# Attention and mixture-of-experts block on eight cores: the first head's maxima laid as a row by TensorE, its placements issued first, two maxima moved behind the first scores, the routing shortened, the expert bias term in float16

## What was changed

The diff does seven things. (1) The first head's maxima are reduced to float16 columns (`mcol_first`). Four matmuls, each with one such column as its stationary operand and a float16 identity, lay them on partition 64 of bank 7, and ScalarE writes them from there straight to the row, without a DMA. (2) The placements of pair 0 are issued head by head, the five of the first head ahead, with a semaphore of their own. (3) Six maxima instead of eight stand ahead of the first scores; the seventh follows in step 0, the eighth in step 1. (4) In step 0 the scores come ahead of the projection, and steps 2 and 3 swap their use of bank 7, so that the second head's maxima are transposed in step 3. (5) The low part of step 1's exponentials is made by VectorE, not GpSimd. (6) The routing works on the exponentials, without the sum, reciprocal and product that normalised them first. (7) The routing weights are split into high and low float16 parts, stacked on 72 rows, transposed in float16 and multiplied by a float16 stack of the bias; the bias is loaded three times and split by GpSimd.

```diff
-        return [("proj", 2, "k0"), ("proj", 0, "v1"), ("rows", 0, 1), ("proj", 2, "k1"), ("proj", 2, "q"),
+        return [("proj", 2, "k0"), ("proj", 0, "v1"), ("proj", 2, "k1"), ("rows", 0, 1), ("proj", 2, "q"),
-FIRST_MAX, NATURAL_MAX = 8, 6
-NATURAL = set(range(NATURAL_MAX)) | set(range(8, 12))
-MAX_DONE = [8, 8, 9, 10, 12, 14, 15, 16]
+FIRST_MAX = 6
+NATURAL = set(range(FIRST_MAX)) | set(range(8, 12))
+MAX_DONE = [7, 8, 9, 10, 12, 14, 15, 16]
 def scores_first(g):
-    return g == 1
+    return g in (0, 1)
 def low_by_vector(g):
-    return (STEPS <= g < MAX_FASTER and g % 4 == 3) or g in (53, 55, 56, 58, 60, 61, 63)
+    return g == 1 or (STEPS <= g < MAX_FASTER and g % 4 == 3) or g in (53, 55, 56, 58, 60, 61, 63)
-ROUTING_REST, ROUTING_T, B2_TERM = (8, 35), (13, UNITS + 13), (15, UNITS + 15)
+ROUTING_REST, ROUTING_T, B2_TERM = (8, 35), (14, UNITS + 14), (16, UNITS + 16)
+HIGH_A, LOW_B, HIGH_C = 0, 32, 64
+STACK_ROWS = HIGH_C + EXPERTS
+ROUTING_STACK = HLAG + FC, 36
...
+        def row_placed(pair, h):
+            if (pair, h) == (0, 0):
+                return s_mr, 1
+            return s_row[h], 16 * (pair + h)
...
-            sp.dma_start(b2_sb[:], dram["b2"]).then_inc(s_small, 16)
+            sp.wait_ge(s_b2_clear, 1)
+            for r in (HIGH_A, LOW_B, HIGH_C):
+                sp.dma_start(b2_sb[r:r + EXPERTS, :], dram["b2"]).then_inc(s_small, 16)
...
-            place_q_high(0)
-            place_k_high(0)
-            place_q_low(0)
-            place_k_low(0)
+            for h in range(2):
+                place_q_high(0, [h])
+                place_k_high(0, [h])
+                place_q_low(0, [h])
+                place_k_low(0, [h])
...
             def rows_of_max(pair, h):
                 pe.wait_ge(s_red, 8 * pair + 4 * h + 4)
                 pe.wait_ge(*bank7_free(("rows", pair, h)))
+                if (pair, h) == (0, 0):
+                    pe.wait_ge(s_ident16, 1)
+                    for t in range(QT):
+                        ins = pe.matmul(psum[HEAD:HEAD + 1, 7, t * P:(t + 1) * P], mcol_first[:, t:t + 1], ident16[:],
+                                        start=True, stop=True)
+                    ins.then_inc(s_mt, 1)
+                    return
                 pe.transpose(psum[0:QT, 7, 0:P], mcol[:, pair % 2, h, :], ident[:]).then_inc(s_mt, 1)
             def scores(g):
-                if g == FIRST_USE[pair]:
+                if g == 0:
+                    pe.wait_ge(s_first, FIRST_HEAD)
+                if g == FIRST_USE[pair, 1 if pair == 0 else 0]:
+                    pe.wait_ge(*stacks_placed(pair))
                     pe.wait_ge(*second_stacks_placed(pair))
-                        pe.wait_ge(s_row[h], 16 * (pair + 1))
+                        pe.wait_ge(*row_placed(pair, h))
...
             def transpose_routing(a):
-                    ins = pe.transpose(psum[0:EXPERTS, 6, t * P:(t + 1) * P], rt[:, HT * a + t, :], ident[:])
+                    ins = pe.transpose(psum[0:STACK_ROWS, 6, t * P // 2:(t + 1) * P // 2].bitcast(F16),
+                                       rt_stack[:, HT * a + t, :], ident16[:])
             def b2_term(a):
                     ins = pe.matmul(psum[:, 6, t * P:(t + 1) * P], rT[:, (HT * a + t) * P:(HT * a + t + 1) * P],
-                                    b2_sb[:], start=True, stop=True)
+                                    b2_stack[:], start=True, stop=True)
...
# ScalarE, rows_of_max
+                if (pair, h) == (0, 0):
+                    nc.scalar.activation(q_max[HEAD:HEAD + 1, 0, 0, :], psum[HEAD:HEAD + 1, 7, :], ACT.Copy,
+                                         bias=HEADROOM / SCALE, scale=-1.0).then_inc(s_mr, 1)
+                    return
...
# GpSimd, ahead of the layernorm, and in add_rows (step 55)
+            nc.gpsimd.tensor_copy(ident16[:], ident[:]).then_inc(s_ident16, 1)
+                nc.gpsimd.tensor_copy(b2_stack[:], b2_sb[:]).then_inc(s_b2_high, 1)
+                c = slice(HIGH_C, HIGH_C + EXPERTS)
+                nc.gpsimd.tensor_tensor(b2_stack[c, :], b2_sb[c, :], b2_stack[c, :], ALU.subtract).then_inc(s_b2_low, 1)
# VectorE, at the start
+            nc.vector.memset(b2_sb[:], 0.0).then_inc(s_b2_clear, 1)
+            nc.vector.memset(rt_stack[:], 0.0).then_inc(s_stack_clear, 1)
# VectorE, routing
-                link(nc.vector.reduce_sum(rs[:, 1, tt], ex[:, tt, :], AX.X))
-                link(nc.vector.reciprocal(rs[:, 2, tt], rs[:, 1, tt]))
-                link(nc.vector.tensor_tensor(pr[:, tt, :], ex[:, tt, :], rs[:, 2, tt].unsqueeze(2).to_broadcast(wide),
-                                             ALU.mult))
+            def routing_stack(a):
+                tt = slice(HT * a, HT * (a + 1))
+                dve.wait_ge(s_stack_clear, 1)
+                dve.wait_ge(s_rt, a + 1)
+                high = rt_stack[:, tt, HIGH_A:HIGH_A + EXPERTS]
+                nc.vector.tensor_copy(rt_stack[:, tt, HIGH_C:HIGH_C + EXPERTS], rt[:, tt, :])
+                nc.vector.tensor_copy(high, rt[:, tt, :]).then_inc(s_rt_high, 1)
+                dve.wait_ge(s_rt_high, a + 1)
+                nc.vector.tensor_tensor(rt_stack[:, tt, LOW_B:LOW_B + EXPERTS], rt[:, tt, :], high,
+                                        ALU.subtract).then_inc(s_rt_stack, 1)
```

More of the change, by code:

```diff
@@ L210, in build_program @@
         psum = stack.enter_context(nc.psum_tensor("psum", [P, 8, 512], F32))
-        ident = sb("ident", [P, P], F32)
+        ident, ident16 = sb("ident", [P, P], F32), sb("ident16", [P, P], F16)
         xb = sb("xb", [P, KT, P], F32)
@@ L217, in build_program @@
         rows = sb("rows_sb", [P, ROWS], F32)
-        wr_sb, b2_sb = sb("wr_sb", [P, EXPERTS], F32), sb("b2_sb", [EXPERTS, P], F32)
+        wr_sb, b2_sb = sb("wr_sb", [P, EXPERTS], F32), sb("b2_sb", [STACK_ROWS, P], F32)
+        b2_stack = sb("b2_stack", [STACK_ROWS, P], F16)
         neg_half = sb("neg_half", [P, KT], F32)
@@ L233, in build_program @@
         v_ext = sb("v_ext", [P, 2, KT, 2, V1 + 1], F16)
+        mcol_first = sb("mcol_first", [P, QT], F16)
         mcol, mrow = sb("mcol", [P, 2, 2, QT], F32), sb("mrow", [QT, 2, 2, P], F16)
@@ L246, in build_program @@
         x2_hi, x2_lo = sb("x2_hi", [P, QUERIES], F16), sb("x2_lo", [P, QUERIES], F16)
[L247 to L250, removed]
+        lg, lg2, ex, rest, wsel, rt = (sb(n, [P, QT, EXPERTS], F32)
+                                       for n in ("lg", "lg2", "ex", "rest", "wsel", "rt"))
+        top, rs = sb("top", [P, QT, 8], F32), sb("rs", [P, 2, QT], F32)
+        rt_stack, rT = sb("rt_stack", [P, QT, STACK_ROWS], F16), sb("rT", [STACK_ROWS, QUERIES], F16)
         h32, h_lo = sb("h32", [P, HBUF, HALF], F32), sb("h_lo", [P, HBUF, HALF], F16)
@@ L263, in build_program @@
         s_late = [sem(f"late_loaded{i}") for i in range(SLOTS_STAGE)]
+        s_ident16, s_b2_clear, s_b2_high, s_b2_low = (sem(n) for n in ("ident16_ready", "b2_cleared", "b2_hi_ready",
+                                                                       "b2_lo_ready"))
+        s_stack_clear, s_rt_high, s_rt_stack = (sem(n) for n in ("routing_stack_cleared", "routing_hi_ready",
+                                                                 "routing_stack_ready"))
         s_ident0, s_ident, s_half = sem("ident_cleared"), sem("ident_ready"), sem("neg_half_ready")
@@ L278, in build_program @@
         s_mx, s_red = sem("max_scores_ready"), sem("tile_max_done")
+        s_first = sem("first_head_placed")
         s_mt, s_mr = sem("max_transposed"), sem("max_rows_ready")
@@ L335, in placed_before, with in_first_head @@
             return pair // STACKS + 1
+        def in_first_head(pair):
+            return 1 if pair % STACKS == 0 else 0
         def stacks_placed(pair):
-            return s_kq[pair % STACKS], 16 * 8 * placed_before(pair)
+            return s_kq[pair % STACKS], 16 * (8 * placed_before(pair) - 4 * in_first_head(pair))
         def second_stacks_placed(pair):
-            return s_lo1[pair % STACKS], 16 * 2 * placed_before(pair)
+            return s_lo1[pair % STACKS], 16 * (2 * placed_before(pair) - in_first_head(pair))
+        FIRST_HEAD = 16 * 5
+        def row_placed(pair, h):
+            if (pair, h) == (0, 0):
+                return s_mr, 1
+            return s_row[h], 16 * (pair + h)
         def proj_bank(i):
@@ L375, in sync_program, with stack_signal, place_k_high, place_k_low @@
             sp.dma_start(wr_sb[:], dram["wr"]).then_inc(s_small, 16)
-            sp.dma_start(b2_sb[:], dram["b2"]).then_inc(s_small, 16)
-            def place_k_high(pair):
+            sp.wait_ge(s_b2_clear, 1)
+            for r in (HIGH_A, LOW_B, HIGH_C):
+                sp.dma_start(b2_sb[r:r + EXPERTS, :], dram["b2"]).then_inc(s_small, 16)
+            def stack_signal(pair, h):
+                return s_first if (pair, h) == (0, 0) else s_kq[pair % STACKS]
+            def place_k_high(pair, heads=range(2)):
                 b = pair % STACKS
```

(83 more changed lines are left out.)

## What the kernel has to compute

```python
def attn(x):                       # x is (4, 1024, 128); H = 16 heads of K = 64
    q, k, v = x @ Wq + bq, x @ Wk + bk, x @ Wv + bv
    a = softmax(q @ k.T / sqrt(64), axis=-1)
    y = x + (a @ v) @ Wo + bo
    return (y - mean(y)) * rsqrt(var(y) + 1e-3) * gamma + beta

def ffn(x):                        # 8 experts of width 512, two of them per token
    route = softmax(x @ Wr + br)
    routed = route * mask_of_top_2(route)
    routed = routed / routed.sum(-1)
    h = relu(x @ W1[e] + b1[e])    # for every expert e
    return sum_e routed[e] * (h @ W2[e] + b2[e])

x = x + attn(layernorm(x))
x = x + ffn(layernorm(x))
```

## The kernel as it stood

| what | before |
|---|---|
| median of 3 runs | 238.01 us (237.81 to 238.1) |
| profiled execution, its own time | 237.29 us |
| its span on the slowest core (3), of 233.7 to 235.6 us on all | 235.6 us |
| busy: PE / DVE / POOL / ACT | 96% / 75% / 74% / 62% |
| granted TensorE clock, 40 slices | 9 tenths or more in each |
| chain of waits: PE / SyncE queue / DMA | 89% / 2% / 2% |
| score matmuls (lines 533 and 537) in the chain | 22% |
| last DMA before the first scores, landed | 23.5 us |

### Its profile

The page is one execution under the profiler, slowest core; times in us unless marked ns, Lnnn a source line. Parts: engine busy times, 40 slices in busy tenths (PEclk is TensorE's granted clock), DMA queues, the critical chain, the costliest instruction groups (busy, mean ns, idle before and its releaser), DMA issues.

```text
span 235.6 us, 8452 instructions; the slowest of 8 cores (233.7 to 235.6 us)
## 1 busy us (share of the span) xinstructions
PE 227.1 (96%) x3050; PEld 168.0 (71%) x3050; DVE 176.1 (75%) x315; ACT 146.7 (62%) x223; POOL 173.2 (74%) x136
## 2 busy tenths in 40 slices
PE   6987999999999999999999999999999999999995
PEld 6922556656666755665676666788999899898994
DVE  2889569779788787878887899773878668766433
ACT  2376575585686666766756656576635576676671
POOL 5479789997486877577784968896963865867572
PEclk9999999999999999999999999999999999999999
DMA  4975753444508314360800530000000000000000
GB/s 123 262 211 129 168 126 78 181 100 105 181 5 192 119 74 107 96 179 15 190 4 4 123 82 3 0 3 3 3 3 3 6 1 3 3 0 28 3 0 25
DMA packets 11031, 17.31 MB, mean 73 GB/s; under 512 B 2024, under 2 KB 6128, under 8 KB 10992
## 3 DMA queue, kind: packets, MB, share of 16 engines
q1 hardware_dynamic: 10864, 16.76, 26.5%
q10 hardware_dynamic: 128, 0.02, 0.0%
HBM read 7.06 MB, written 0.26 MB: 31 GB/s over the span
## 4 chain that ended last, share of the span: by engine, by line
PE 89%; SPq 2%; ACT 2%; issue 2%; DMA 2%; DVE 1%; ACTq 0%; POOL 0%; DVEq 0%; POOLq 0%
PE psum L537 11%; PE psum L533 11%; PE psum L499 10%; PE psum L576 6%; PE psum L574 6%; PE psum L578 6%; PE psum L475 3%; PE psum L741 3%; PE psum L717 3%; PE psum L743 3%; PE psum L742 3%; PE psum L721 3%; PE psum L718 3%; PE psum L461 2%; DMA k_one<-k_nat 2%
## 5 line engine op out<-in xcount | busy, mean ns | idle before, releaser
L1017 POOL TENSOR_TENSOR probs_lo<-probs 128x1024 f16<-128x1024 f32 x48 | 97.9, 2048 | 31.4 <-ACT probs L871 30.3
L1101 DVE TENSOR_REDUCE mcol<-psum 128x1 f32<-128x1024 f32 x64 | 77.4, 1220 | 11.8 <-PE psum L499 11.5
L871 ACT ACTIVATE probs<-psum 128x1024 f32<-128x1024 f32 x64 | 65.5, 1025 | 31.2 <-PE psum L533 27.5
L574 PE MATMUL psum<-v_ext,probs 128*128 128x65 f16 x512 | 53.7, 192 | 0.0
L576 PE MATMUL psum<-v_ext,probs 128*128 128x64 f16 x512 | 53.7, 195 | 0.0
L578 PE MATMUL psum<-v_ext,probs_lo 128*128 128x65 f16 x512 | 53.5, 191 | 0.0
L574 PEld LDWEIGHTS psum<-v_ext,probs 128*128 128x128 bf16 x512 | 47.8, 97 | 5.7
L576 PEld LDWEIGHTS psum<-v_ext,probs 128*128 128x128 bf16 x512 | 47.6, 97 | 5.5
L578 PEld LDWEIGHTS psum<-v_ext,probs_lo 128*128 128x128 f16 x512 | 47.5, 99 | 0.0
L1035 POOL TENSOR_TENSOR h_lo<-h 128x256 f16<-128x256 f32 x48 | 31.0, 657 | 11.2 <-ACT h L909 10.1
L537 PE MATMUL psum<-q_both,k_stack 128*128 128x512 f16 (+1 forms) x160 | 38.1, 336 | 0.9 <-DMA k_one<-k_nat 0.8
(11 more groups left out here) (119 smaller groups left out, 425.7 us busy)
## 6 DMA issues: line engine op xcount, KB each, us to landing
stage<-late SPq DMA_DIRECT2D x9, 512.0 KB, 5.5
k_stack<-k_nat SPq DMA_DIRECT2D x32, 128.0 KB, 2.4
q_both<-q_nat SPq DMA_DIRECT2D x16, 128.0 KB, 2.5
k_one<-k_nat SPq DMA_DIRECT2D x16, 128.0 KB, 2.4
stage<-w_rest SPq DMA_DIRECT2D x3, 384.0 KB, 6.9
q_both<-q_nat SPq DMA_DIRECT2D x16, 64.0 KB, 2.1
xb<-x SPq DMA_DIRECT2D x2, 256.0 KB, 3.8
stage<-w_first SPq DMA_DIRECT2D x3, 128.0 KB, 4.5
```

The source lines that it names most:

```text
L574: pe.matmul(o, ph, v[:, 0:HEAD + 1], start=(kt == 0 and t == 0), stop=False, skip_group_check=True)
L871: nc.scalar.activation(probs[:, g % RING, :], unit_banks(("scores", g)).rearrange("p a b -> p (a b)"), ACT.Exp, scale=SCALE).then_inc(s_ex ...
L1017: nc.gpsimd.tensor_tensor(probs_lo[:, g % RING, :], p, high_half(p), ALU.subtract).then_inc(s_lop, 1)
L1101: nc.vector.reduce_max(mcol[:, pair % 2, h, t:t + 1], unit_banks(("max", m)), AX.XY).then_inc(s_red, 1)
```

## Expected

The prediction took TensorE to bound the kernel. It summed 1.0 us from the start and 1.2 us from the tail to 2.2 us, so 235.8 us, with a range of 234.7 to 237.2 us.

## On the chip

Change in run time: -0.51%.

The kernel after takes 236.62 us (median of 6 runs, 236.32 to 237.06), the kernel before beside it 238.06 us: a ratio of 0.9949 with a 95% interval of 0.9935 to 0.9964. The pair was timed a second time later, with 236.3 us against 237.39 us, a ratio of 0.9952 (0.994 to 0.9964). So the change takes 1.1 to 1.4 us off, about 0.5%. Executions more than 1.5% above the fastest of their kernel, most of them with one die at a lower granted clock, are left out of the ratios and of the table of spans further down.

The account below looks back on a forecast made before the run.

Parts of the forecast that it names:

- TensorE bounds the kernel, and what its start gains is carried to the end: Whole kernel: TensorE idle for 0.4 us of 130 from 45 to 175 us, so a start gain lasts to the end.
- The start fills 1.17 us of idle time: First scores: earlier placements let TensorE fill its 1.17 us idle from 20.10 to 23.64 us; start gains 1.0 us net.
- The new waits cost 0.7 us: Start: waits for the seventh maximum and, in step 3, the transpose of the second head's maxima together cost 0.7 us.
- The tail gives 1.2 us: Tail: float16 bias matmuls save 0.5 us in each half of the queries, routing transposes 0.2 us more; 1.2 us in all.
- VectorE's shorter routing isn't on the chain: Tail routing: VectorE's shorter work isn't on the chain of waits; the sum has no gain for it.
- The rival on the slower side: Step 4: second head's row lands late, stall of 2 us, kernel 238.6 us; slower by over 0.2% given 0.06.

## Afterwards

### Why the prediction was right in its range and wrong in its parts

The prediction was 235.8 us, 2.2 us under the time before, with a range of 234.7 to 237.2 us; 236.62 us was measured, 1.4 us under the 238.06 us beside it, and 1.1 us under in a second comparison. Direction and range held, in part by luck: the start was given 1.0 us of gain and cost time, and the range was wide enough to take that error. The sum had 1.0 us for the start and 1.2 us for the tail. The main cause of the measured gain is the tail: with the routing and bias parts alone the kernel took 236.26 us, a ratio of 0.9957 to the kernel before, and with the start's parts alone it took 237.66 us, a ratio of 1.0022 (1.0008 to 1.0035).

- **TensorE bounds the kernel, and what its start gains is carried to the end.** This held. With the seventh and eighth maxima's reductions cut short on VectorE, step 4 (of the 64 attention steps, counted from 0) came 0.66 us earlier and the end 0.64 us earlier; a late placement of 1.0 us stayed 1.0 us to the end.
- **The start fills 1.17 us of idle time.** This step failed. The idle time was read on the slowest core. There the last placement needed 4.04 us to land, and TensorE waited 0.84 us for it; on six of the eight cores of the same execution the scores followed the eighth maximum with no wait. On those cores there was little to fill. The first scores did come 1.9 us earlier, but mostly because a projection and two maxima now stand behind them. What was filled on a core that had not waited is a wait of 0.29 us ahead of the eighth maximum and one of 0.46 us ahead of the projection in step 4.
- **The new waits cost 0.7 us.** This term was too small. The wait at the second head's transpose was foreseen, for VectorE's low part of the projection before it, and measured 0.83 us. Another 0.45 us of TensorE's time went by at step 2, of which the trace gives 0.3 us to the seventh maximum's reduction. That is 1.3 us against 0.7 us, and more than was filled: step 4 came 0.4 us later than on a core of the kernel before that had not waited for a placement. The reductions were only a part of what held the transpose: with these cut from 1.21 to 0.28 us the wait was still 0.63 us. The chain from the projection through ScalarE and VectorE to the transpose is longer than the work between them on TensorE.
- **A loss that the prediction didn't have.** With the new start, the fifth of the 64 expert slots comes 0.6 us later behind the first, on all eight cores, with the old tail and the new. TensorE idles twice for 0.28 us there, ahead of the logits and of a context product; in the trace VectorE's closing of a context and its low part of exponentials (1.48 us where it took 1.22 us before) end ahead of the two. The closing came 0.35 us late because VectorE's 444th entry in the trace starts 0.4 us late in every kernel, and the start's parts moved the closing onto it; in the kernel before, the delay is hidden beside an operation of 1.22 us. The position is shown by all traces, its effect by their comparison alone, since no run moved VectorE's order and nothing else. What delays this entry, and the longer low part, stay open.
- **The tail gives 1.2 us.** Right as a number, by terms that cancelled: the routing and bias parts alone ended the span 1.2 us earlier after the first projection and took 1.0 us off the time. The bias term fell from 0.64 to 0.13 us in each half. By the Trainium skill, page "FP8 and Floating Point Precision", section "TensorE Precision Notes", true float32 takes four passes through the array; the trace has more than the fourfold cost, with 0.32 us for a float32 matmul of 128 columns, its weights loaded in 0.18 us, against 0.06 us in float16. Transposes and bias term took 0.73 us off in each half of the queries, where 0.6 us was said. TensorE then came 0.8 us earlier to a product for which VectorE had to add an expert, and VectorE only 0.2 us earlier, so it waited 0.5 us. The shorter routing gave 0.25 us, which the sum did not have.
- **VectorE's shorter routing isn't on the chain.** This step failed. The shorter routing alone, on the kernel before, took the time to 237.04 us against 237.39 us (ratio 0.9984, 0.9972 to 0.9996). Of this, 0.25 us is an idle time on TensorE that the profile books as "issue", with no engine's name, while the low part that the product needs stands in VectorE's queue behind the routing.
- **What the start did give.** A kernel's time is its slowest core. Over the timed runs the slowest core stood 0.87 us above the mean of the eight before and 0.39 to 0.62 us after. With the old order of the placements put back in the kernel after, five of the eight cores waited 0.2 to 1.1 us for one, the difference was 1.49 us, and the time 238.36 us (ratio 1.0031, 1.001 to 1.0053). So the start's parts cost 0.8 us on the mean core, and give back 0.2 to 0.4 us of it on the slowest. No trace of a kernel with the new order has TensorE waiting for a placement, on any core. That the two halves together gain more than their sum (0.5% against 0.2%) is hinted at and not settled: the difference is about as large as the intervals leave open.
- **The rival on the slower side**, a second head's row that lands late for step 4, did not come: TensorE has no wait there, and is busy for 8.00 of 8.00 us from 29 to 37 us.

### What to carry to other kernels

Before an idle time on the slowest core is counted as a gain, look at the same wait on the other cores: if it is a transfer that landed late on one or two of them, only the slowest core has it, and a change that gives all cores another order may cost them more than it removes. Work that is moved ahead of a wait gains only if the next thing that the engine needs also comes earlier, so follow the queue of the engine that feeds it for a few steps. A float32 matmul with few rows between float16 ones is worth splitting by hand: two of them in each half cost 0.5 us of the bounding engine each time. And where a part of the kernel slows down that the change didn't touch, compare the order numbers of the engine's entries in the trace: a delay that stays at one number, while the work around it moves, comes from the order and not from the work.

### What the runs showed of the hardware that was not expected

One and the same copy inside the core's own memory (128 KB by the profile) took 4.04 us from issue to landing on core 3 of the kernel before and 4.22 us on core 6, by the chain of waits, where the median of such copies on core 2 was 2.4 us.

VectorE is late at fixed places of its instruction order. In the kernel before the 188th, the 316th, the 444th and the 572nd of its entries in the trace, 128 apart, each start 0.42 to 0.46 us behind the one ahead, on all eight cores; three of them follow a semaphore instruction, behind which the next entry starts otherwise 0.06 or 0.07 us later. In all eight kept traces the 188th is 0.42 to 0.44 us behind. Whether such a delay costs time depends on what runs beside it.

A short wait was once followed by the lower clock. On core 6 of the kernel with the old order of the placements, the 1.12 us for a late placement, soon after a wait of 0.38 us, was followed by matmuls of 512 columns 0.43 us apart, the lower level of the clock (granted 0.73 from 20 to 24 us, 0.90 from 24 to 30 us), and the core's span was over 2 us longer than the others'. In the kernel before, waits of 0.84 and 0.93 us at the same place left the clock at 1.00, though TensorE was idle there for 1.27 and 1.35 us of the same 4 us, against 1.12 us here. So that the wait brought the clock down is not shown. The Trainium skill, page "TensorE: Matmul & The Clock Gate", section "Wait — 56ns, not 53.3ns?", gives 426.7 ns from start to start for 512 columns on a cold array and 215.7 ns on a warm one; the trace agrees with both.
